# Attention over a sparse graph on eight cores: new step orders, one load for the query, key and value weights, the key bias added row by row, one-pass small products, and feed-forward weights that wait for gathers

**Profile.** How to read it: one execution, slowest core, us unless ns; L and a number is a source line. 1 busy time by engine, 2 the same in 40 slices (tenths; PEclk the granted TensorE clock), 3 DMA queues, 4 the chain that set the end, 5 groups by cost and what they waited for, 6 DMA issues and landing times.

```text
span 122.9 us, 1586 instructions; the slowest of 8 cores (120.0 to 122.9 us)
## 1 busy us (share of the span) xinstructions
PE 93.0 (76%) x434; PEld 67.8 (55%) x434; DVE 69.4 (56%) x214; ACT 52.9 (43%) x135; POOL 44.6 (36%) x65
## 2 busy tenths in 40 slices
PE   0669104999506969858998979999999999899900
PEld 0332002466303458344885557996899889699700
DVE  2017985308880068989988979962774273321060
ACT  3103100033705078665873383658436524955610
POOL 4001200018273001892479067926008450076220
PEclk9999999999995599999999999999999999999998
DMA  3999999999999940201002101000000000002011
GB/s 54 298 252 289 339 292 345 355 333 314 327 327 331 299 197 8 81 12 40 0 3 43 43 3 45 0 5 0 0 0 0 5 0 0 0 6 79 11 43 56
DMA packets 4113, 14.86 MB, mean 121 GB/s; under 512 B 642, under 2 KB 1922, under 8 KB 2820
## 3 DMA queue, kind: packets, MB, share of 16 engines
q1 hardware_dynamic: 3376, 13.11, 32.3%
q0 software_dynamic: 576, 1.57, 5.5%
q10 hardware_dynamic: 148, 0.02, 0.2%
HBM read 14.17 MB, written 0.52 MB: 120 GB/s over the span
## 4 chain that ended last, share of the span: by engine, by line
PE 42%; DVE 19%; DMA 16%; issue 14%; ACT 2%; POOL 2%; SPq 0%; DVEq 0%; POOLq 0%
PE ps L1079 11%; PE ps L1066 10%; DMA adjb<-in_adj 9%; DMA work<-in_x,raw 7%; PE ps L1011 4%; DVE raw L658 4%; PE ps L1049 3%; PE ps L940 3%; PE ps L1004 2%; DVE ps L722 2%; PE ps L983 1%; DVE work L716 1%; DVE wv L765 1%; DVE placed L742 1%; PE ps L949 1%
## 5 line engine op out<-in xcount | busy, mean ns | idle before, releaser
L658 DVE FIND_INDEX8 raw<-ones,adjb 128x8 uint32<-128x2056 int32 x8 | 18.4, 2294 | 0.0
L983 PE MATMUL ps<-ident,work 128*128 128x128 f32 x24 | 5.6, 326 | 14.5 <-DMA work<-in_x,raw 8.5
L494 ACT ACTIVATE work<-adjb 128x2048 uint8<-128x2048 int32 x8 | 15.3, 1918 | 0.1
L1066 PE MATMUL ps<-h1T,w 128*128 128x128 f32 x128 | 15.3, 276 | 0.0
L1066 PEld LDWEIGHTS ps<-h1T,w 128*128 128x128 f32 x128 | 15.0, 192 | 0.2
L983 PEld LDWEIGHTS ps<-ident,work 128*128 128x128 f32 x24 | 3.0, 163 | 18.4 <-DMA work<-in_x,raw 10.5
L940 PE MATMUL ps<-wqkv,xTs 128*128 128x512 f32 x16 | 11.2, 838 | 0.0
L504 ACT COPY QB<-ps 128x264 f32<-128x264 f32 x4 | 1.5, 380 | 19.1 <-PE ps L949 17.3
L698 DVE TENSOR_SCALAR work<-ps,cnt 128x128 f32<-128x128 f32 x4 | 1.6, 412 | 13.1 <-PE ps L958 13.1
L378 POOL DMA_INDIRECT work<-in_x,idx x4 | 4.1, 1017 | 12.0 <-DVE idx L710 11.1
L1004 PE MATMUL ps<-wqkv,work 128*128 128x256 f32 x32 | 8.4, 384 | 0.0
(11 more groups left out here) (139 smaller groups left out, 193.8 us busy)
## 6 DMA issues: line engine op xcount, KB each, us to landing
adjb<-in_adj SPq DMA_DIRECT2D x8, 1024.0 KB, 17.7
w<-in_w1T SPq DMA_DIRECT2D x1, 1024.0 KB, 25.2
w<-in_w2T SPq DMA_DIRECT2D x1, 1024.0 KB, 25.0
wqkv<-in_wqkvT SPq DMA_DIRECT2D x1, 512.0 KB, 11.8
xTs<-in_xT SPq DMA_DIRECT2D x1, 512.0 KB, 12.0
xr<-in_x_own SPq DMA_DIRECT2D x1, 512.0 KB
out_rows<-ob SPq DMA_DIRECT2D x4, 128.0 KB, 2.1
...
```

The source lines that it names most:

```text
L494: nc.scalar.activation(junk, adjb[:, i * UW:i * UW + HALF], ACT.Square, accum_out=sq[:, i:i + 1]).then_inc(squared, 1)
L658: nc.vector.max_index(raw[:, t, b * FOUND:(b + 1) * FOUND], ones8[:, :], adjb[:, i * UW:(i + 1) * UW]).then_inc(found, 1)
L983: ins = nc.tensor.transpose(dst[:, c * P:(c + 1) * P], xg[:, t, k, c * P:(c + 1) * P], ident[:, :])
L1066: ins = nc.tensor.matmul(dst[:, j * P:(j + 1) * P], w1[:, k, c * P:(c + 1) * P], h1T[:, k, :], start=(k == 0), stop=(k == KD - 1))
```

**Timings so far.**

| | before |
|---|---|
| time, median of 3 runs | 124.85 us (124.71 to 125.16) |
| time of the profiled execution | 124.63 us |
| its span, slowest core (others) | 122.9 us (120.0 to 122.9) |
| TensorE busy in matmuls | 93.0 us (76%), 434 instructions |
| VectorE busy | 69.4 us (56%), 214 instructions |
| ScalarE busy | 52.9 us (43%), 135 instructions |
| GpSimd busy | 44.6 us (36%), 65 instructions |
| DMA, adjacency, 8 loads of 1 MB | 17.7 us from issue to landing (median) |
| DMA, w1 and w2, 1 MB each | 25.2 and 25.0 us from issue to landing |
| DMA, gathers near k=0, near k=1, rest | 8.3, 5.4, 5.8 us to landing (median of 4 each) |

**Reference program.**

```python
mask = adj.astype(float32) + eye(n)            # adj: 4096 x 4096 int32, each entry 1 with chance 0.000488281
q = (h @ Wq.T + bq).reshape(n, 8, 32)          # h: 4096 x 256; k and v likewise
scores = einsum('nhd,mhd->hnm', q, k) / sqrt(32)
attn = softmax(where(mask == 0, -1e9, scores))
ctx = einsum('hnm,mhd->nhd', attn, v).reshape(n, 256)
h1 = layer_norm(h + ctx @ Wo.T + bo, ln1_g, ln1_b)
ff = relu(h1 @ W1.T + b1) @ W2.T + b2          # width 1024
out = layer_norm(h1 + ff, ln2_g, ln2_b)
```

**Modification.**

1. The step lists of all four engines are new. On GpSimd the first three near gathers stand ahead of the first `q_add`; on TensorE `prefix:0` stands ahead of the first products.
2. The query, key and value weights come in one load (`wqkv`) after the first two adjacency halves. The `fold` step and its 8 extra columns are gone; instead GpSimd multiplies each tile's queries by the key bias (`q_bk`) and VectorE sums them by head (`bk_score`).
3. `list`, `back` and `mxe` take float32r operands; `mxe` is one product in the small bank, and its other term is added by a new VectorE step, `less_rest`, before the exponential.
4. The load of w1, and w2 behind it on the same queue, waits until gather k=1 of tile 2 has landed. The order of the loads is otherwise the same.

```diff
@@ -2,7 +2,7 @@
 from concourse import mybir
 from contextlib import ExitStack
 
-F32, I32, U32, U8 = mybir.dt.float32, mybir.dt.int32, mybir.dt.uint32, mybir.dt.uint8
+F32, F32R, I32, U32, U8 = mybir.dt.float32, mybir.dt.float32r, mybir.dt.int32, mybir.dt.uint32, mybir.dt.uint8
 ALU, ACT, AX = mybir.AluOpType, mybir.ActivationFunctionType, mybir.AxisListType.X
 P = 128
 H = 8
@@ -25,40 +25,41 @@
 
 
 TENSOR_STEPS = steps("""
-    qk_over:0 tail_over:0 turn:0.0 own_kv:0 own_q:0 own_kv:1 prefix:0 own_q:1 own_kv:2 list:0 qx:0 own_q:2 turn:0.1
-    turn:1.0 own_kv:3 spread_T:0 own_q:3 prefix:1 spread_T:1 list:1 near_v:0.0 near_k:0.0 turn:1.1 turn:0.2 near_k:0.1
-    rest_kv:0 near_v:0.1 turn:1.2 turn:2.1 near_k:1.0 back:0 rest_kv:1 turn:2.0 prefix:2 qx:1 mxe:0 turn:3.0
-    near_k:1.1 ctx:0 near_v:1.0 list:2 near_v:1.1 near_k:2.0 near_k:2.1 ctxT:0 back:1 qx:2 wo:0 mxe:1 turn:2.2
-    spread_T:2 prefix:3 rest_kv:2 list:3 turn:3.1 qx:3 spread_T:3 ctx:1 near_k:3.0 back:2 near_k:3.1 near_v:2.0 mxe:2
-    h1T:0 turn:3.2 near_v:2.1 ctxT:1 ff1:0.0 wo:1 ff1:0.1 rest_kv:3 ctx:2 ff2:0 ctxT:2 back:3 h1T:1 near_v:3.0 wo:2
-    mxe:3 ff1:1.0 ff1:1.1 ctx:3 near_v:3.1 h1T:2 ff2:1 ctxT:3 ff1:2.0 wo:3 ff1:2.1 h1T:3 flags:0 ff2:2 ff1:3.0 ff1:3.1
-    ff2:3
+    qk_over:0 tail_over:0 prefix:0 own_kv:0 list:0 own_q:0 turn:0.0 own_kv:1 own_q:1 own_kv:2 turn:0.1 prefix:1
+    own_q:2 own_kv:3 turn:1.0 spread_T:0 list:1 own_q:3 qx:0 near_k:0.0 turn:0.2 rest_kv:0 spread_T:1 near_k:0.1
+    turn:1.1 near_v:0.0 turn:1.2 near_v:0.1 back:0 near_k:1.0 mxe:0 rest_kv:1 qx:1 ctx:0 prefix:2 near_v:1.0
+    near_v:1.1 near_k:1.1 turn:2.0 list:2 ctxT:0 turn:3.0 near_k:2.0 turn:2.1 back:1 wo:0 near_k:2.1 turn:2.2 mxe:1
+    spread_T:2 rest_kv:2 prefix:3 qx:2 near_v:2.0 list:3 turn:3.1 near_v:2.1 qx:3 ctx:1 h1T:0 spread_T:3 near_k:3.0
+    ff1:0.0 back:2 ctxT:1 near_k:3.1 turn:3.2 mxe:2 wo:1 ff1:0.1 rest_kv:3 ctx:2 ff2:0 ctxT:2 h1T:1 near_v:3.0 back:3
+    wo:2 mxe:3 ff1:1.0 ff1:1.1 near_v:3.1 h1T:2 ctx:3 ff2:1 ctxT:3 ff1:2.0 wo:3 ff1:2.1 h1T:3 flags:0 ff2:2 ff1:3.0
+    ff1:3.1 ff2:3
 """)
 SCALAR_STEPS = steps("""
-    q_bias:0 tail:0 own:0 turn:0.0 own:1 qx:0 square:2.0 turn:0.1 own:2 turn:1.0 own:3 spread_T:0 square:2.1
-    spread_T:1 turn:1.1 turn:0.2 square:1.1 rest_kv:0 turn:1.2 turn:2.1 square:3.0 exp_near:0 rest_kv:1 turn:2.0 qx:1
-    mxe:0 turn:3.0 square:3.1 square:0.1 ctxT:0 qx:2 mxe:1 turn:2.2 spread_T:2 rest_kv:2 turn:3.1 exp_near:1 qx:3
-    square:1.0 root1:0 spread_T:3 mxe:2 h1T:0 turn:3.2 ctxT:1 exp_near:2 ff1:0.0 root1:1 ff1:0.1 rest_kv:3 square:0.0
-    ctxT:2 h1T:1 exp_near:3 mxe:3 root1:2 ff1:1.0 ff1:1.1 h1T:2 ctxT:3 ff1:2.0 root1:3 ff1:2.1 h1T:3 root2:0 root2:1
-    ff1:3.0 ff1:3.1 root2:2 root2:3
+    tail:0 qk:0 own:0 turn:0.0 square:0.0 own:1 turn:0.1 own:2 turn:1.0 own:3 spread_T:0 qx:0 turn:0.2 rest_kv:0
+    spread_T:1 turn:1.1 turn:1.2 square:3.0 exp_near:0 exp_rest:0 square:3.1 rest_kv:1 qx:1 turn:2.0 ctxT:0 turn:3.0
+    turn:2.1 square:1.0 turn:2.2 spread_T:2 exp_near:1 exp_rest:1 rest_kv:2 qx:2 root1:0 turn:3.1 qx:3 h1T:0
+    spread_T:3 ff1:0.0 ctxT:1 exp_near:2 square:2.0 exp_rest:2 turn:3.2 ff1:0.1 root1:1 rest_kv:3 square:1.1 ctxT:2
+    h1T:1 root2:0 root1:2 exp_rest:3 exp_near:3 ff1:1.0 ff1:1.1 h1T:2 square:2.1 square:0.1 ctxT:3 ff1:2.0 root1:3
+    ff1:2.1 h1T:3 root2:1 ff1:3.0 ff1:3.1 root2:2 root2:3
 """)
 VECTOR_STEPS = steps("""
-    find:0.0 find:0.1 fold:0 near_key:0 rest_keys:0 find:1.0 pairs:0 find:1.1 near_key:1 index:0 rest_keys:1 find:2.0
-    pairs:1 find:2.1 index:1 near_key:2 find:3.0 near_prod:0 near_score:0 rest_score:0 place:0 rest_keys:2 max:0
-    less:0 find:3.1 weigh_rest:0 weigh_near:0 pairs:2 near_prod:1 near_key:3 index:2 ctxn:0 rest_score:1 place:1
-    near_score:1 max:1 rest_keys:3 near_prod:2 weigh_rest:1 pairs:3 norm1:0 less:1 index:3 rest_score:2 place:2
-    weigh_near:1 near_score:2 max:2 nh:0 ctxn:1 less:2 near_prod:3 weigh_rest:2 near_score:3 norm1:1 weigh_near:2
-    ctxn:2 rest_score:3 place:3 flags:0 nh:1 norm2:0 max:3 norm1:2 less:3 nh:2 weigh_rest:3 weigh_near:3 ctxn:3
-    norm2:1 norm1:3 nh:3 flags2:0 norm2:2 norm2:3 norm2b:3
+    find:0.0 find:0.1 near_key:0 rest_keys:0 pairs:0 find:1.0 index:0 find:1.1 near_key:1 rest_keys:1 find:2.0 pairs:1
+    bk_score:0 find:2.1 near_key:2 index:1 rest_keys:2 find:3.0 near_prod:0 rest_score:0 place:0 near_score:0 max:0
+    less:0 bk_score:1 less_rest:0 weigh_near:0 weigh_rest:0 find:3.1 ctxn:0 pairs:2 near_prod:1 index:2 rest_score:1
+    place:1 near_score:1 max:1 less:1 near_key:3 bk_score:2 rest_keys:3 less_rest:1 weigh_near:1 pairs:3 norm1:0
+    bk_score:3 weigh_rest:1 nh:0 near_prod:2 index:3 rest_score:2 place:2 ctxn:1 near_score:2 max:2 less:2 less_rest:2
+    near_prod:3 weigh_near:2 norm1:1 weigh_rest:2 near_score:3 nh:1 rest_score:3 place:3 ctxn:2 norm2:0 max:3 norm1:2
+    less:3 less_rest:3 nh:2 weigh_rest:3 weigh_near:3 ctxn:3 norm2:1 flags:0 norm1:3 nh:3 flags2:0 norm2:2 norm2:3
+    norm2b:3
 """)
 GPSIMD_STEPS = steps("""
-    near:0.0 q_add:0 near:0.1 near:1.0 own:0 near:1.1 rest:0 q_add:1 near:2.0 rest:1 near:2.1 rest_prod:0 bias_b2:0
-    q_add:2 near:3.0 own:1 weigh_own:0 add_rows:0 rest_prod:1 q_add:3 rest:2 bias_x:0 own:2 near:3.1 rest_prod:2
-    rest:3 weigh_own:1 add_rows:1 residual:0 own:3 bias_x:1 bias_x:2 weigh_own:2 add_rows:2 rest_prod:3 weigh_own:3
-    residual:1 bias_x:3 add_rows:3 residual:2 affine:0 affine:1 residual:3 affine:2
+    near:0.0 near:0.1 near:1.0 q_add:0 rest:0 own:0 near:1.1 q_add:1 q_bk:0 q_bk:1 near:2.1 rest:1 bias_x:0
+    rest_prod:0 near:3.0 near:2.0 weigh_own:0 add_rows:0 rest_prod:1 q_add:2 q_add:3 q_bk:2 own:1 rest:2 near:3.1
+    q_bk:3 bias_x:1 weigh_own:1 own:2 add_rows:1 rest_prod:2 rest:3 own:3 bias_b2:0 weigh_own:2 bias_x:2 add_rows:2
+    bias_x:3 rest_prod:3 residual:0 weigh_own:3 residual:1 add_rows:3 residual:2 residual:3 affine:0 affine:1 affine:2
 """)
 LOADS = steps("""
-    adj:0.0 adj:0.1 wq:0 wkv:0 xT:0 adj:1.0 adj:1.1 adj:2.0 adj:2.1 wo:0 x_own:0 adj:3.0 adj:3.1 w1:0 w2:0
+    adj:0.0 adj:0.1 wqkv:0 xT:0 adj:1.0 adj:1.1 adj:2.0 adj:2.1 wo:0 x_own:0 adj:3.0 adj:3.1 w1:0 w2:0
 """)
 
 
@@ -77,7 +78,7 @@
     U = 4
     HU = KF // U
     QW = D + H
-    KV = QW
+    KV = D
 
     ctx = ExitStack()
     with ctx:
@@ -87,13 +88,12 @@
         def sem(name):
             return ctx.enter_context(nc.semaphore(name))
 
-
-        wqkv = sb("wqkv", [P, KD, 3 * D + H])
+        wqkv = sb("wqkv", [P, KD, 3 * D])
         wo = sb("wo", [P, KD, D])
         w1 = sb("w1", [P, KD, FF])
         w2 = sb("w2", [P, KF, D])
         rows = sb("rows", [1, 8 * D])
-        q_bias = sb("q_bias", [P, QW])
+        qk_b = sb("qk_b", [P, 2 * D])
         tail_b = sb("tail_b", [P, 6 * D])
         bo_b, g1_b, n1_b, b2_b, g2_b, n2_b = (tail_b[:, i * D:(i + 1) * D] for i in range(6))
         col = sb("col", [P, T + KF + 4 * KD])
@@ -125,7 +125,7 @@
         near_idx = sb("near_idx", [P, T], U32)
         found_hits = sb("found_hits", [P, T * SLOTS])
         cnt = sb("cnt", [P, T])
-        listing = sb("listing", [P, T, 2 * REST])
+        listing = sb("listing", [P, T, 2 * REST], F32R)
         lim = sb("lim", [P, T, SLOTS + 1])
         keyed = sb("keyed", [P, REST])
         idx = sb("idx", [P, T], U32)
@@ -151,12 +151,14 @@
         rest_kv = sb("rest_kv", [P, 2, 2 * D])
         rest_prod = sb("rest_prod", [P, D])
         scr = sb("scr", [P, 2, H])
-        placed = sb("placed", [P, REST, H])
-        nmx = sb("nmx", [P, H])
+        placed = sb("placed", [P, REST, H], F32R)
+        nmx = sb("nmx", [P, H], F32R)
         less = sb("less", [P, 3, H])
+        rest_less = sb("rest_less", [P, H])
+        qbk = sb("qbk", [P, D])
         rden = sb("rden", [P, H])
-        spread = sb("spread", [P, 2, P])
-        rows_of = sb("rows_of", [P, 2, P])
+        spread = sb("spread", [P, 2, P], F32R)
+        rows_of = sb("rows_of", [P, 2, P], F32R)
 
         ctxn = sb("ctxn", [P, D])
         ctxT = sb("ctxT", [P, KD, P])
@@ -199,6 +201,7 @@
         off_p = small[:, 0:1]
         list_p = small[:, 8:8 + 2 * REST]
         back_p = small[:, 40:40 + REST * H].rearrange("p (s h) -> p s h", s=REST)
+        mxe_p = small[:, 152:152 + H]
         bad_p = small[0:1, 160:160 + 3 * T]
         ctx_p, ao_p, ff2_p = ctx_bank[:, 0:QW], ctx_bank[:, 0:D], ff2_bank[:, 0:D]
         taken = [0]
@@ -252,10 +255,10 @@
             return [s for s in [("ctxT", v), ("wo", v), ("norm1", v), ("root1", v), ("nh", v), ("residual", v), ("h1T", v)] +
                     [("ff1", v, i) for i in range(HU)] + [("ff2", v), ("norm2", v), ("root2", v), ("affine", v), ("norm2b", v)] if s[0] in names]
 
-        in_ring = ("spread_T", "qx", "turn", "rest_kv", "mxe", "ctxT", "h1T", "ff1")
+        in_ring = ("spread_T", "qx", "turn", "rest_kv", "ctxT", "h1T", "ff1")
         ring_steps = [s for s in TENSOR_STEPS + [s for t in range(T) for s in after_context(t, in_ring)] if s[0] in in_ring]
 
```

(117 more changed lines are left out.)

6 lines of the change are left out of this document (3 added, 3 removed).

**Predicted.** Bounds: a late start, then TensorE and VectorE. 10 us earlier, minus about 2.4 on VectorE, minus 4 to 5 in waits, plus 2 of TensorE's work saved: about 5 us, so 119.8 us, range 115.5 to 124.0.

**Effect.** Change in run time: -5.6%.

The changed kernel takes 118.0 us (117.58 to 118.64, 4 runs) against 125.0 us (124.71 to 125.64, 4 runs) of the kernel before: a ratio of 0.944 (95% interval 0.938 to 0.950), 7.0 us less. Its profiled execution took 118.64 us, with a span of 116.8 us on the slowest core; the others took 112.6 to 115.9.

A forecast was written before the change was run, and what follows sets the result against it.

The forecast's parts named there:

- The late start: GpSimd, tile 0's second near gather behind `q_add`: starts at 28.02 us, index there at about 17.5; issuing it earlier gains some 10 us.
- the landing of the adjacency half: Before the first `near_prod`: the adjacency for `find:3.0` still lands at about 35 us, so `near_prod` starts at 39 to 41.
- The losses further on: After the first `near_prod`: about 2.4 us lost on VectorE and 4 to 5 where neither engine is free.
- new VectorE work: VectorE: loses the fold before the critical stretch, gains four `bk_score` (about 0.4 us each) and four `less_rest` (about 0.2), near +2.4.
- waits of the new orders: TensorE and VectorE under the new step lists: 4 to 5 us lost where neither engine is free.
- TensorE's work saved: TensorE: perhaps 0.4 us for each `mxe` and a little in `back` and `list`, some 2.5 us, entered as 2.
- The one-pass products: TensorE's `list`, `back` and `mxe`: a little saved in the first two, perhaps 0.4 us per `mxe`, some 2.5 us together.
- The way to the other side: Middle of the kernel: TensorE or VectorE waits for a slowed gather, idle time and halved clock return; about 126 us, slower 0.13.

**Why the prediction was right on the time and wrong on parts of its sum.**

The kernel became 7.0 us faster, 118.0 against 125.0 us. The main cause is where the steps stand in the engines' lists, together with the wait of w1 and w2. The first `near_prod` (VectorE's product for the two near neighbours of tile 0) starts 7.2 us sooner, because the near gathers no longer stand behind `q_add`; and that lead is kept, because TensorE has other work while gathers are slowed by bulk loads. Three pieces were put back alone in the changed kernel: `q_add` ahead of the gathers made it 120.3 us, the turn of tile 3's first gather (TensorE's transposition of its rows) put forward 121.9, w1 and w2 without the wait 121.1.

1. **Two places in the orders carry much of it, but not alone.** With `q_add` back ahead of the near gathers TensorE waited 8.1 us for a gather that was issued at 25.65 us instead of 17.32; that cost 2.3 us. With the turn of tile 3's first gather back ahead of tile 1's work on TensorE the cost was 3.9 us. The wait is worth 3.1 us. These add up to 9.3 us, more than the 7.0, so they overlap. In the old kernel the same moves gained little: with the gathers first 122.6 us against 124.0, with the wait as well 123.2 against 124.3, with the turn moved too 125.2 against 124.4. The new operations in the old orders, without the wait, took 130.4 us, with the places of the new steps chosen by hand. What is left open is how much the other moves bring, and above all the `fold` that no longer stands ahead of the first `prefix` and the query products: the changed kernel with the old `fold` wasn't run.

2. **The late start was read rightly, its size too high.** The prediction said that the second near gather of tile 0, held behind `q_add`, makes everything late, and that the first `near_prod` would start at 39 to 41 us, 10 us sooner. It started at 43.99 on the slowest core (40.7 to 44.0 over all), 7.2 us sooner. The step that failed is the landing of the adjacency half that VectorE searches just before (tile 3's first), put at about 35 us: it landed at 41.57, and VectorE stood idle for 3.2 us before it. One reading was a little off too. The prediction gave TensorE's wait in the kernel before to the third gather, issued at 29.33 us; most of it, 4.28 us, was for the second one, and 1.00 us for the third:

```profile
36.59 0.69 PE L983 MATMUL ps<-ident,work 128*128 128x128 f32 x2 [4.28 <-DMA work<-in_x,near_idx]
```

3. **The losses further on were overrated.** The sum took off 2.4 us for new VectorE work and 4 to 5 us for waits of the new orders, and added 2 us of TensorE's work saved, to end at 5. Of the 7.2 us at the first `near_prod` all were there at the last VectorE instruction (111.29 instead of 118.52 us); the spans differ by 6.1 and the medians by 7.0. VectorE took in 8.59 us of work between 38 and 50 us where it had 5.60, and TensorE, which ran that stretch at a granted clock of 0.78 before, had 1.00. So errors stood against each other: 2.8 us too much at the start and 2 us of savings that no run shows apart, against some 7 us of losses that the end doesn't show. That the forecast of 119.8 us came out only 1.8 us high is in part luck.

4. **The one-pass products brought nothing that can be told from the scatter.** The prediction counted 2 to 2.5 us of TensorE's time for them and for the shorter `mxe`. With those products in float32 again the kernel took 117.7 us. A float32r product of `list`, `back` or `mxe` is one record of mostly 0.25 to 0.4 us, a float32 product two that together take 0.3 to 0.5, so the types are worth about 1 us of TensorE's time or less. What TensorE saves besides is the other product of `mxe`, with the identity, 1.3 us over the four tiles before; what that brought wasn't tried apart.

5. **The wait of w1 and w2 was misjudged as a side matter.** The prediction said that it takes bulk traffic off the gathers of tiles 1 and 2 and puts it onto tile 3's, but gave it no time of its own. It holds for tile 1's gathers and tile 2's second. Tile 2's first gather, however, is issued behind tile 3's first in the new list and falls under w1 and w2 as well: it took 9.38 us. The second weight landed at about 55.8 us and not by 50, still in time. Without the wait the kernel took 121.1 us: tile 1's rest gather then took 10.6 us instead of under 6, and TensorE waited 3.41 us for it. Yet the wait is no gain by itself: in the kernel before, the same line alone made 130.1 us out of about 124.3, since it laid a 10.2 us gather under TensorE's next step in the list.

6. **The way to the other side was a real one.** It was put as idle time and a halved clock returning in the middle because of a slowed gather. Three variants did just that: the changed kernel without the wait (121.1 us), the changed kernel with the turn put forward (121.9 us), and the kernel before with the wait alone (130.1 us). The new list softens it by having tile 1's values and keys ready to run while the first gathers of tiles 3 and 2 are under way: TensorE then waits 2.40 us for tile 2's, where it waits 4.87 for tile 3's with the turn put forward.

```profile
55.60 0.44 PE L986 MATMUL ps<-ident,work 128*128 128x128 f32 x2 [2.40 <-DMA work<-in_x,raw]
```

7. **The clock charges an idle stretch twice.** In these three the granted clock fell to 0.50 at the end of an idle stretch of TensorE of 3.4 to 5.0 us, and products of the same shape then took about twice the time (3.76 instead of 1.97 us for eight matmul records of the same line). By the Trainium skill, TensorE: Matmul & The Clock Gate, part on the HAM clock gate, activity releases the throttle, and the two levels are 1.2 and 2.4 GHz; these rows agree.
